# A three-layer attention kernel: row normalisation moved to ScalarE, large loads and row sums moved, steps interleaved anew

**Profile.** The page is one execution under the profiler, slowest core; times in us unless marked ns, Lnnn a source line. Parts: engine busy times, 40 slices in busy tenths (PEclk is TensorE's granted clock), DMA queues, the critical chain, the costliest instruction groups (busy, mean ns, idle before and its releaser), DMA issues.

```text
span 471.0 us, 7795 instructions
## 1 busy us (share of the span) xinstructions
PE 373.8 (79%) x2864; PEld 196.6 (42%) x2864; DVE 311.9 (66%) x682; ACT 271.4 (58%) x379; POOL 222.4 (47%) x252
## 2 busy tenths in 40 slices
PE   3167987585579387999779996999889868899886
PEld 1044453242234144444344453545533534545354
DVE  3176879769979997978627971897741749181540
ACT  6863643156134421676745666566787868677642
POOL 8232677339549952556444644362654646010110
PEclk9577998689579867999979999999999999999999
DMA  6367330013103030030042003120121223100001
GB/s 194 111 182 246 90 109 13 0 49 123 34 6 100 1 98 2 6 102 1 15 125 68 1 1 106 33 77 9 40 66 21 64 59 100 26 19 6 22 1 45
DMA packets 36737, 27.96 MB, mean 59 GB/s; under 512 B 12495, under 2 KB 35727, under 8 KB 36444
## 3 DMA queue, kind: packets, MB, share of 16 engines
q1 hardware_dynamic: 36700, 27.47, 19.4%
HBM read 5.53 MB, written 1.05 MB: 14 GB/s over the span
## 4 chain that ended last, share of the span: by engine, by line
PE 41%; DVE 23%; ACT 14%; POOL 6%; DMA 6%; SPq 5%; issue 5%; ACTq 0%; DVEq 0%; POOLq 0%
PE ps_o L901 10%; DVE hat L668 8%; PE ps_v L842 7%; DVE negm L727 7%; PE ps_e L868 5%; ACT e L608 5%; SPq L428 4%; DMA q_flat<-m_tr 3%; PE ps_v L934 3%; PE ps_e L796 2%; DMA k_flat<-k 2%; PE ps_e L926 2%; PE ps_v L848 2%; PE ps_e L877 2%; PE ps_v L915 2%
## 5 line engine op out<-in xcount | busy, mean ns | idle before, releaser
L608 ACT ACTIVATE e<-ps_e 77x1024 f32<-77x1024 f32 (+2 forms) x192 | 148.9, 807 | 95.9 <-PE ps_e L868 41.0
L727 DVE TENSOR_REDUCE negm<-ps_v 128x6 f32<-128x462 f32 (+5 forms) x272 | 153.4, 614 | 61.3 <-PE ps_v L842 35.0
L901 PE MATMUL ps_o<-e,v_st 128*32 128x512 f32 (+3 forms) x768 | 83.2, 508 | 5.2 <-POOL e L531 1.9
L524 POOL TENSOR_TENSOR e<-e,weight_t 77x1024 f32<-77x1024 f32 x26 | 61.9, 2400 | 31.0 <-ACT e L608 31.0
L842 PE MATMUL ps_v<-k_flat,q_flat 125*128 125x512 bf16 (+3 forms) x256 | 63.3, 318 | 13.9 <-DVE negm L727 9.2
L531 POOL TENSOR_SCALAR_AFFINE_SELECT e<-e 128x256 f32<-128x256 f32 x96 | 39.7, 415 | 56.4 <-ACT e L608 55.6
L868 PE MATMUL ps_e<-q_flat,k_flat 128*128 128x512 bf16 (+3 forms) x256 | 55.4, 306 | 4.0 <-DMA q_flat<-m_tr 2.4
L668 DVE TENSOR_SCALAR hat<-res,mv,rstd 128x128 f32<-128x128 f32 x64 | 54.3, 908 | 3.0 <-POOL rstd L502 3.0
L367 POOL TENSOR_TENSOR rot<-rot,tab 128x512 f32<-128x512 f32 (+1 forms) x28 | 27.6, 1007 | 52.6 <-ACT rot L571 52.6
L502 POOL TENSOR_TENSOR rstd<-var,minus_half 128x4 f32<-128x4 f32 x16 | 16.7, 1043 | 64.3 <-DVE var L662 64.1
L848 PE MATMUL ps_v<-causal,ident 128*128 128x128 bf16 (+2 forms) x176 | 45.0, 256 | 0.0
(11 more groups left out here) (114 smaller groups left out, 539.0 us busy)
## 6 DMA issues: line engine op xcount, KB each, us to landing
q_flat<-q SPq DMA_DIRECT2D x108, 128.0 KB
k_flat<-k SPq DMA_DIRECT2D x36, 128.0 KB
kc_flat<-kc SPq DMA_DIRECT2D x72, 19.2 KB
w<-in_weights SPq DMA_DIRECT2D x1, 1088.0 KB, 5.5
h_tr<-in_x_t SPq DMA_DIRECT2D x4, 256.0 KB, 3.2
resb<-in_x SPq DMA_DIRECT2D x4, 256.0 KB, 4.8
tab<-in_rope SPq DMA_DIRECT2D x1, 1024.0 KB, 8.8
out<-res SPq DMA_DIRECT2D x4, 256.0 KB, 2.3
```

Of the source, the lines that this page charges most:

```text
L524: pool.tensor_tensor(both, both, weight_t[:, :].unsqueeze(1).broadcast_to([SK, 2, S]), ALU.mult)\
L608: act.activation(e[0:keys, place % 2, 2 * u:2 * u + 2, 0:cols], ps_e[0:keys, E_AT[at] % E_RING, :, 0:cols], ACT.Exp).then_inc(e_done, 1)
L727: dve.tensor_reduce(negm[n % RING][:, t, h:h + heads], src[:, 0:heads * keys].rearrange("p (h k) -> p h k", h=heads), AX_X, ALU.max, negat ...
L901: ins = pe.matmul(ps_o[32 * j:32 * j + 32, S - cols:S], v_st[n % RING][:, at_v:at_v + 32], e[:, place % 2, j, 0:cols], start=first, stop=l ...
```

**Starting point.**

| | before |
|---|---|
| median of 3 runs | 474.27 us |
| the profiled execution | 472.73 us, span 471.0 us, mean granted clock 0.917 |
| TensorE busy | 373.8 us (79%) |
| VectorE busy | 311.9 us (66%) |
| ScalarE busy | 271.4 us (58%) |
| GpSimd busy | 222.4 us (47%) |
| chain that ended last | TensorE 41%, VectorE 23%, ScalarE 14%, GpSimd 6%, DMA 6% |
| `hat` on the chain | 8% of the span |

**Reference program.**

```python
B, S, SK, D, H, FF = 4, 512, 77, 128, 16, 512      # head width 8

def layer0(q, ctx, mask):                          # cross attention, residual, normalised behind it
    s = einsum(heads(q @ Wq.T + bq), heads(ctx @ Wk.T + bk)) / sqrt(8)
    s = where(mask == 0, -1e9, s)
    e = exp(s - max(s)) * mask
    o = (e / (sum(e) + 1e-9)) @ heads(ctx @ Wv.T + bv)
    x = o @ Wo.T + bo + q
    return ln(x) * ln_g + ln_b

def layer1(x, y):
    h = ln(x) * g1 + b1                            # self attention, causal, rotary
    x = x + causal_attention(rope(h @ Wq1 + bq1), rope(h @ Wk1 + bk1), h @ Wv1 + bv1) @ Wo1 + bo1
    h = ln(x) * g2 + b2                            # cross attention over y = ctx, rotary
    x = x + attention(rope(h @ Wq2 + bq2), rope(y @ Wk2 + bk2), y @ Wv2 + bv2) @ Wo2 + bo2
    h = ln(x) * g3 + b3
    return x + gelu(h @ fc1_w + fc1_b) @ fc2_w + fc2_b
```

**Patch.**

- Step `hat` is done by ScalarE as Identity with scale rstd and bias `offset`; GpSimd makes offset = -mean * rstd with two more operations behind its power. `post_norm` stays on VectorE.
- The load of the later weights (1088 KB) and of the rotary tables (1024 KB) is issued behind the stacks of item 2 instead of behind the first item's maxima.
- GpSimd adds the output bias row to the residual of a batch at that batch's own `turn_max` step, instead of for all four at the first.
- Of the 32 weighings of the first layer GpSimd has 15 instead of 26. Other items are turned by VectorE (0, 4, 10 instead of 0, 2, 4), the causal cuts are dealt out otherwise (12 of 16 on GpSimd before, 12 after), and TAKES is a new order.
- ScalarE's first `keep` of an item waits for an earlier item's fc2, and TensorE's first `pv` waits for the values; the new order needs both.

```diff
--- before.py
+++ after.py
@@ -147,17 +147,17 @@
 
 
 WEIGHS = (
-    ("pool", "dve", "pool", "dve", "dve", "pool", "pool", "dve"),
-    ("pool", "pool", "pool", "dve", "pool", "pool", "pool", "dve"),
-    ("pool", "pool", "pool", "pool", "pool", "pool", "pool", "pool"),
-    ("pool", "pool", "pool", "pool", "pool", "pool", "pool", "pool"),
+    ("pool", "dve", "pool", "dve", "dve", "dve", "pool", "dve"),
+    ("dve", "pool", "pool", "dve", "pool", "dve", "dve", "dve"),
+    ("dve", "pool", "dve", "pool", "dve", "dve", "pool", "dve"),
+    ("dve", "pool", "dve", "pool", "pool", "pool", "pool", "pool"),
 )
 
-TURNED_BY_DVE = (0, 2, 4)
+TURNED_BY_DVE = (0, 4, 10)
 
 CUTS = (
-    "pool", "pe", "pe", "pool", "pool", "pool", "pool", "pe",
-    "pool", "pool", "pool", "pool", "pool", "pool", "pool", "pe",
+    "pe", "pe", "pool", "pool", "pool", "pool", "pool", "pool",
+    "pool", "pe", "pool", "pool", "pool", "pool", "pool", "pe",
 )
 
 
@@ -193,14 +193,14 @@
 
 
 TAKES = (
...
     "f"
 )
 
@@ -285,6 +285,7 @@
         mv = several(B, "mv", [P, T, 2])
         var = several(B, "var", [P, T])
         rstd = several(B, "rstd", [P, T])
+        offset = several(B, "offset", [P, T])
 
 
         q_flat = several(Q_RING, "q_flat", [P, H * S], BF16)
@@ -458,9 +459,11 @@
                     sp.dma_start(q_st[n % Q_RING][M_ROW:M_ROW + PARTS], m_tr[n % RING][:]).then_inc(m_stacked[n % RING], 16)
                     if n == 0:
 
-                        sp.dma_start(w[:, W_FIRST:N_W], weights[:, W_FIRST:N_W]).then_inc(rest_in, 16)
                         inputs(3)
-                        sp.dma_start(tab[:], rope).then_inc(tab_in, 16)
+                if (kind, n, k) == ("kc_parts", 2, 1):
+
+                    sp.dma_start(w[:, W_FIRST:N_W], weights[:, W_FIRST:N_W]).then_inc(rest_in, 16)
+                    sp.dma_start(tab[:], rope).then_inc(tab_in, 16)
                 if kind == "fc2":
                     sp.wait_ge(v_out, V_AT[at] + 1)
                     sp.dma_start(out[b].rearrange("(t p) d -> p t d", p=P), y[b][:]).then_inc(y_stored, 16)
@@ -497,9 +500,14 @@
             pool.memset(e[P // 2:P], 0.0).then_inc(e_set, 1)
             pool.wait_ge(e_set, 1)
 
-            def inverse_deviation(b, n):
+            def inverse_deviation(b, n, with_offset):
                 pool.wait_ge(var_ready[b], n)
-                pool.tensor_tensor(rstd[b][:], var[b][:], minus_half[:], ALU.pow).then_inc(rstd_ready[b], 1)
+                power = pool.tensor_tensor(rstd[b][:], var[b][:], minus_half[:], ALU.pow)
+                if with_offset:
+                    settle(power)
+                    settle(pool.tensor_tensor(offset[b][:], mv[b][:, :, 0], rstd[b][:], ALU.mult))
+                    power = pool.tensor_scalar(offset[b][:], offset[b][:], -1.0, None, ALU.mult)
+                power.then_inc(rstd_ready[b], 1)
 
             def add_row(b, src, r):
 
@@ -508,12 +516,11 @@
 
             for at, (kind, n, k) in enumerate(ORDER):
                 a, b = n // B, n % B
-                if (kind, n) == ("turn_max", 0):
+                if (kind, k) == ("turn_max", 0) and a == LAYER0:
 
                     pool.wait_ge(rows_in, 16)
-                    for batch in range(B):
-                        pool.wait_ge(x_in[batch], 16)
-                        add_row(batch, resb, R_BO0)
+                    pool.wait_ge(x_in[b], 16)
+                    add_row(b, resb, R_BO0)
                 if turner(n) == "pool":
                     turn_and_split(pool, at, kind, n, k)
                 if kind == "exp" and a == LAYER0 and weigher(n, k) == "pool":
@@ -531,7 +538,7 @@
                     pool.affine_select(out=both, in_=both, pattern=[[0, 2], [1, P]], compare_op=ALU.is_ge, fill=0.0,
                                        base=0, channel_multiplier=-1).then_inc(e_cut, 1)
                 if kind == "stats":
-                    inverse_deviation(b, a + 1 + k if a == LAYER0 else a + 2)
+                    inverse_deviation(b, a + 1 + k if a == LAYER0 else a + 2, a != LAYER0 or k == 1)
                 if kind == "hat":
 
                     add_row(b, res, NEXT_ROW[a])
@@ -608,10 +615,18 @@
                     act.activation(e[0:keys, place % 2, 2 * u:2 * u + 2, 0:cols], ps_e[0:keys, E_AT[at] % E_RING, :, 0:cols],
                                    ACT.Exp).then_inc(e_done, 1)
                 if kind == "keep":
+                    if k == 0 and n >= RING and (n - RING) // B == CROSS:
+                        act.wait_ge(v_full, V_AT[PLACE[("fc2", n - RING, 0)]] + 1)
                     act.wait_ge(pv_done, pv_at(n, len(STEPS[a]) // 2 * (k + 1)))
                     act.activation(o_un[n % RING][:, k, :], ps_o[:, :], ACT.Copy).then_inc(o_copied, 1)
                 if kind == "turn_out":
                     act.activation(o_tr[b][:], src, ACT.Copy).then_inc(e_done, 1)
+                if kind == "hat":
+                    act.wait_ge(rstd_ready[b], a + 2)
+                    for t in range(T):
+                        ins = act.activation(hat[n % RING][:, t, :], res[b][:, t, :], ACT.Identity,
+                                             bias=offset[b][:, t:t + 1], scale=rstd[b][:, t:t + 1])
+                    ins.then_inc(hat_ready, 1)
                 if kind == "turn_hat":
                     g, bias = LN_GB[a]
                     act.activation(h_tr[b][:], src, ACT.Identity, bias=vec[:, bias:bias + 1], scale=vec[:, g:g + 1])\
@@ -764,8 +779,6 @@
                 if kind == "shift":
                     linked(dve.tensor_tensor(res[b][:], hat[n % RING][:], row[:, R_B0:R_B0 + 1, :].broadcast_to([P, T, D]),
                                              ALU.add))
-                if kind == "hat":
-                    normalised(n, a + 2).then_inc(hat_ready, 1)
                 if kind == "fc2":
                     dve.wait_ge(resb_ready[b], N_ATT + 1)
                     dve.tensor_tensor(y[b][:], src.rearrange("p (t d) -> p t d", t=T), resb[b][:], ALU.add).then_inc(v_out, 1)
@@ -880,6 +893,8 @@
                 if kind == "pv":
                     bank, i, kt = STEPS[a][k]
                     place = pv_at(n, k)
+                    if k == 0:
+                        pe.wait_ge(v_out, V_AT[PLACE[("v", n, 0)]] + 1)
                     if a == LAYER0:
 
                         so_far = [weigher(*divmod(i, 2 * len(CROSS_STEPS))) for i in range(2 * place + 2)]
```

More of the change, by code:

```diff
@@ L195 @@
 TAKES = (
[L196 to L203, removed]
+    "ppppppppppvppMppMpMMMMMMvMMMMMMMMMpMMpppMMMMAMAMAMApAMAAAAMAAAAMMMAAMMppAMAMAApcMccAApMccMcAAAMAAvpA"
+    "cAMMcApAAMvAMpMpcMMAAccpMMccpkApMMAcAAMMAMAMMAcAAcMMpMMMAAMMMMpAAMMMppMMMAMMAAMMMAcMcpMcMkAAMMMMMMcM"
+    "AMAAMMMMMvAAcpMAMAAccMMMMMMMAcMAMMMMpAMMMcMMMAcpMAMMAMMAMAMpMAMAAAAMAAcMAMMAAMAMMcAMAcAAMAvpAMMMAMMA"
+    "MMcAMAAMApAApMAMAMAMcMAAAAMAAMAcMAMAAAAMAAAAkAApAAcAAcAAAAAAMMMpAApMAMAMMAMAMMAMpMMMAMAMAMMAMMMAMAMM"
+    "AAcMAAMMAvAMMAAAAMAcMMAMAApMMAMAMAMMpAMAMMAAAMAMMcAAMAAAApAvcAAkcAAAAMAMAAApMAMMAAMAMMAMAMAAMMMAAMMA"
+    "MAApMAMMAMAMMAMpApMAAMMAAMMMAAMAAcAMAMAMMAMpAMMAMMAMMMMcAAMMcAMMMAAMAMAApAvAMAAcMAAMpAMAApAAcpAAcAAM"
+    "AAAAApAAAAcAAAMAcpMAAAMAAMAAAMApMAMAAAMAAAAAAAAAAMpAAMAMcpMAMcAAcMApMAMAApAMcMpAAAAvcMAApAMMvMAMMcpA"
+    "cAcMMpAAAMMcMMpMMAAAcpApAAAfAMvfAAAMMcAMMcMAMAMAAcMAMMAAMMcAAAAcAAMMfAAcAAAAAAAfAccAAAAAAcAcccfccfcf"
     "f"
```

**Estimate beforehand.** The prediction took VectorE to set the first layer's pace and TensorE to be nearly always busy later (53.6 of 60 us). Its terms summed as 474.3 - 9 - 4 + 2 = 463 us, range 451 to 474.

**Outcome.** The edit saved 5.2% of the run time.

The changed kernel takes 448.25 us (median of 4 runs, 446.96 to 450.35) against 473.44 us for the kernel before (median of 4, 470.84 to 475.09): a ratio of 0.9477 with a 95% interval of 0.9417 to 0.9537, 25 us less. The forecast was 463 us with a range of 451 to 474. The profiled span went from 471.0 to 445.9 us and the mean granted clock from 0.917 to 0.969.

A forecast was written before the change was run, and what follows sets the result against it.

The forecast's parts named there:

- Normalisations that move to ScalarE: First layer: four take 1.5 us on ScalarE; four items' 17 us on VectorE become 6 us plus GpSimd's 2, about 9 us off.
- Shorter normalisations that stay on VectorE: VectorE's remaining normalisations, which stretch beside GpSimd, should shrink; 4 us gained together with a shorter first-item wait for GpSimd weighings.
- the first item's wait: First item's wait for three GpSimd weightings should shorten; 4 us gained together with the shrinking of VectorE's remaining normalisations.
- 2 us given back: Eleven weightings move from GpSimd to VectorE, 17 us more for VectorE and 26 us less for GpSimd; 2 us lost.
- No gain at the start: Start should hardly move: later large loads help first stacked maxima by perhaps 1 us, one more transfer group stands ahead.
- ScalarE's in-order wait: Later layers: ScalarE waits for GpSimd before normalising, holding back exponentials; new interleaving roughly makes up for it.
- The forecast's way to the slower side: In-order wait of about 1.5 us at twelve items, plus 17 us of weightings unhidden in first layer: 481 us; slower: 0.10.

**Why the prediction had the right direction and too small a size.**

**What made the kernel faster.** The gain of 25 us (473.44 to 448.25 us) is made in the first layer, where GpSimd's work on large tiles held up VectorE's normalisations. The last residual sum of that layer comes at 170.6 us instead of 193.9 us, and everything behind it takes what it took before (256.7 and 254.9 us to the last item's sum, 17.0 us from there to the end in both). The normalisations took 4 to 9 us for four where GpSimd worked nearly all along beside them, and 1.1 us where it did so for 0.3 us or less. On the chain of waits from 60 us to that sum they stood with 34.6 us before and 2.2 us after. With GpSimd's 26 multiplications of the exponentials by the mask (weighings) cut to eight columns, and all else as before, the kernel took 437.51 us, 37 us less, and the first layer 33 us less.

The change takes 11 of these weighings off GpSimd, gives step `hat`, 48 of the 64 normalisations, to ScalarE, and has an order in which the 16 others stand in GpSimd's gaps. The new order is needed, but gives nothing by itself: with the order alone the kernel took 480.68 us, with `hat` on ScalarE alone 486.91 us, with all the change but the order 491.63 us, each slower than before. Taken out of the changed kernel one at a time, `hat` on ScalarE cost 16 us (464.06 us) and the new dealing of the weighings 17 us (465.71 us), so that under the new order each of the two gains without the other.

**Normalisations that move to ScalarE, forecast at about 9 us off the chain in the first layer.** Right for the old order: the four groups took 16.9 us on VectorE and 6.6 us on ScalarE, with 0.6 us per item for GpSimd's two further operations (for the first item from 80.17 to 80.76 us), and alone, under the old order, they shortened the first layer by 8 us. Under the new order they are worth about 16 us there (186.8 against 170.6 us), because on VectorE they also wait in its queue: the first began at 86.42 us instead of 80.79 us. Four took 1.65 us, 0.41 us each, where 0.37 us was estimated (one record by itself lasts 0.48 us; they overlap). The Trainium skill, "ScalarE: Activation LUTs", section "Rules for kernel authors", budgets about 0.3 us plus 0.83 ns per element; by it an estimate for 128 elements is 0.41 us, and the trace agrees.

**Shorter normalisations that stay on VectorE, forecast together with the first item's wait at 4 us.** This is the step that failed: the term was too small. The first normalisation of the four items took 22.4 us before and 4.5 us after, 18 us less. It was nearly all on the path: with only `hat` moved, these normalisations still stood on the first layer's chain with 21.1 us. The forecast knew the mean of 908 ns over all 64, but not that single instructions went up to 4.8 us where the unhindered one takes 0.34 us; the average hid two kinds of instruction. The other part of the term, the first item's wait for weighings, hardly changed: its first normalisation begins 0.9 us earlier (73.46 instead of 74.35 us). The forecast also treated the weighings as work to be summed up for each engine. What they did besides was to hold up the other engine's instructions on SBUF tiles.

**2 us given back for VectorE's 11 further weighings.** As a cost of VectorE this was too small: its weighings grew by 20.7 us of busy time (9.3 to 30.0 us) and stand on the first layer's chain with 10.4 us, where there were none. Against that GpSimd's 7.0 us there are gone, and in the new order the first layer was 19 us shorter with the new dealing than without (170.6 against 189.8 us). Under the old order it didn't help: `hat` on ScalarE alone took 486.91 us, and with the weighings, the moved loads and the row sums 491.63 us.

**No gain at the start from the moved loads.** Right: the first item's sum stands at 68.69 us before and at 69.12 us after.

**ScalarE's in-order wait, made up for by the new order.** The outcome is right: with the new order nothing is lost behind the first layer. The reason holds only in part. Under the old order `hat` on ScalarE cost 16 us between the first layer and the last item's sum and 5.5 us at the tail. The tail's part was such a wait: with five steps of the old order moved, the feed-forward of item 10 ahead of the last item's normalisation among them, the tail went from 22.5 to 17.0 us. The 16 us were not. The forecast's way to the slower side, 481 us, is its 463 us with twelve waits of 1.5 us added; the 17 us of weighings that it names as well would make it 496 us. The change without its order took 491.63 us.

**What stays open.** The 16 us in the later layers under the old order stayed when the waits for the offset were moved away. The traces show where they lie and not why: on the chain of that stretch ScalarE has 52.1 instead of 38.7 us (7.9 us of it the normalisations themselves) and TensorE 140.9 instead of 131.1 us, at a granted clock of 0.96 instead of 0.99. How much of the gain in the first layer is the clock's was not measured by itself either. From 60 us to the last sum of the layer TensorE was busy 97.2 us before and 86.6 us after for nearly the same number of matmuls (584 and 588 recorded), at a granted clock of 0.82 and 0.95, so up to 11 us may hang on it, if all of that was on the path. In the run with the weighings cut, where the first layer was 33 us shorter, the clock was 0.92. The moved loads and row sums were not run alone.

**What to carry to other kernels.**

Where VectorE and GpSimd both work on large SBUF tiles, look at the spread of one instruction's duration, not at its mean. Here it was 0.33 to 4.82 us around a mean of 0.91 us, and the time above the minimum went when the normalisations stood in GpSimd's gaps or on ScalarE. Judge such a move together with the order of the steps. In this kernel the order alone made it 1.6% slower, the normalisations on ScalarE alone 2.3% slower, and everything together 5.2% faster. When work moves to another in-order engine, move its place in the order too, behind whatever that engine can do while the input is made.

**What was not expected of the hardware.**

A VectorE instruction that is held up doesn't always get in at the end of the GpSimd instruction beside it. The longest normalisation lasted 4.82 us, more than two of GpSimd's weighings of 2.32 us. Between 155.5 and 164.3 us of the kernel before four of them took about as long as five GpSimd instructions in a row (8.70 and 8.42 us). Small ones are hit as well: with the weighings dealt as before in the changed kernel, a subtraction of 128x64 elements took 3.53 us instead of 0.22 us.

Not all of VectorE's work is hit. Its reductions to the row maxima, which read TensorE's results in PSUM, took the same in the kernel before, in the kernel after and with GpSimd's weighings cut:

```profile
L727 DVE TENSOR_REDUCE negm<-ps_v 128x1 f32<-128x512 f32 x64 | 39.9, 683 | 16.3 <-PE ps_v L848 15.9
L742 DVE TENSOR_REDUCE negm<-ps_v 128x1 f32<-128x512 f32 x64 | 40.2, 683 | 13.3 <-PE ps_v L861 12.9
L727 DVE TENSOR_REDUCE negm<-ps_v 128x1 f32<-128x512 f32 x64 | 39.9, 682 | 14.0 <-PE ps_v L848 13.7
```

GpSimd's own weighings stayed close to their time (2400 ns before, 2494 ns after, on average) while VectorE's went from 1218 ns with GpSimd's weighings cut to 1776 ns in the changed kernel, so that most of the price of a meeting was VectorE's. GpSimd isn't spared altogether: the first item's rstd took 1.94 us in the kernel after, beside a weighing of VectorE, and 1.02 us in the kernel before.
